# Two layer norms around a feed-forward: VectorE's normalizing step is given to ScalarE, and GpSimd makes the bias for it

**Profile.** One profiled execution on the slowest core, in us unless ns is written; L12 is line 12 of the kernel. 1 busy time (PEld: TensorE's weight loads), 2 busy tenths in 40 slices (PEclk: granted clock), 3 DMA queues, 4 the chain that ended last, 5 costly groups with the idle time before them and its releaser, 6 DMA issues.

```text
span 613.9 us, 10584 instructions
## 1 busy us (share of the span) xinstructions
PE 472.9 (77%) x3392; PEld 363.1 (59%) x3392; DVE 322.8 (53%) x1322; ACT 236.3 (38%) x476; POOL 270.3 (44%) x376
## 2 busy tenths in 40 slices
PE   4799999999989976787856664667999999997000
PEld 3477767667646643565635443346999988897000
DVE  5887786678553668799955432300222232322273
ACT  3555444544543332323232332242444443542043
POOL 7200000110001446356888875510466556566593
PEclk9899999999989987957797786878999999999655
DMA  8910000000000000000010121334322222221631
GB/s 285 358 34 18 19 18 1 2 1 1 2 1 0 2 1 0 2 0 19 18 35 32 58 66 57 102 110 139 112 72 78 81 71 77 80 64 38 231 129 68
DMA packets 23220, 38.08 MB, mean 62 GB/s; under 512 B 4384, under 2 KB 14880, under 8 KB 22912
## 3 DMA queue, kind: packets, MB, share of 16 engines
q1 hardware_dynamic: 13248, 23.78, 12.1%
q0 software_dynamic: 4544, 9.45, 4.6%
q10 hardware_dynamic: 5376, 4.20, 2.0%
HBM read 21.74 MB, written 15.66 MB: 61 GB/s over the span
## 4 chain that ended last, share of the span: by engine, by line
PE 54%; POOL 15%; DVE 12%; another core or an unknown queue 7%; issue 5%; ACT 4%; DMA 2%; POOLq 0%; DVEq 0%; ACTq 0%; SPq 0%
PE pQKV L883 6%; POOL xs L504 5%; PE pF L601 4%; PE pPK L792 4%; PE pPK L599 3%; PE pPQ L883 3%; PE pKV L676 3%; PE pPK L600 3%; PE pF L705 3%; PE pPK L601 3%; PE pF L599 3%; PE pF L600 2%; DVE MID L1098 2%; PE pQKV L845 2%
## 5 line engine op out<-in xcount | busy, mean ns | idle before, releaser
L566 POOL DMA_INDIRECT ys<-MID,PQT x78 | 75.8, 972 | 25.7 <-issue 25.7
L444 POOL TENSOR_TENSOR ve<-mv,eps 128x4 f32<-128x4 f32 x40 | 8.2, 206 | 176.1 <-DVE mv L1091 176.0
L504 POOL DMA_INDIRECT xs<-PL,SLOT x64 | 62.5, 976 | 18.6 <-issue 18.6
L1404 DVE TENSOR_SCALAR MID<-pQKV,PQT 128x128 f32<-128x128 f32 x40 | 12.2, 346 | 74.5 <-remote 46.2
L599 PE MATMUL pPK<-XFH,E1H 128*128 128x512 f16 x32 | 15.2, 475 | 40.5 <-ACT HT L1015 23.0
L792 PE MATMUL pPK<-ATX,w_s 128*128 128x512 f32 x64 | 37.3, 720 | 9.7 <-ACT HT L995 8.8
L448 POOL TENSOR_TENSOR rs<-ve,halves 128x4 f32<-128x4 f32 x40 | 40.7, 1017 | 3.1
L883 PE MATMUL pQKV<-E,HT 128*128 x320 | 39.2, 276 | 1.7 <-ACT HT L1047 1.1
L437 POOL TENSOR_TENSOR held<-halves 128x1 f32<-128x1 f32 x47 | 9.3, 197 | 67.9 <-DVE MID L1404 58.2
L883 PEld LDWEIGHTS pQKV<-E,HT 128*128 128x128 f32 x320 | 37.3, 192 | 2.4 <-issue 2.2
L883 PE MATMUL pPQ<-E,HT 128*128 x304 | 37.3, 276 | 0.8 <-DVE MID L1404 0.8
(11 more groups left out here) (256 smaller groups left out, 1319.0 us busy)
## 6 DMA issues: line engine op xcount, KB each, us to landing
PQT<-xs SPq DMA_DIRECT2D x39, 132.0 KB
PQT<-in_ew1T SPq DMA_DIRECT2D x1, 2304.0 KB, 9.7
E<-in_ew2T SPq DMA_DIRECT2D x1, 2304.0 KB, 10.3
X<-in_x SPq DMA_DIRECT2D x8, 256.0 KB, 6.1
HT<-in_ew1T SPq DMA_DIRECT2D x8, 256.0 KB, 4.2
sh<-PK ACTq DMA_DIRECT2D x8, 256.0 KB
PQT<-sh SPq DMA_DIRECT2D x8, 256.0 KB, 4.2
PQT<-ys SPq DMA_DIRECT2D x4, 512.0 KB
```

Of the source, the lines that this page charges most:

```text
L504: eng.indirect_dma_start(xs, bass.IndirectOffsetOnAxis(SLOT[:, g, t, a:a + 1], 0), PL[:, g, t, a, :], None).then_inc(s_scat[g], 16)
L566: eng.indirect_dma_start(ys, bass.IndirectOffsetOnAxis(XS[q][:, t, ID_AT:ID_AT + 1].bitcast(U32), 0), Y[q][:, t, :], None).then_inc(s_ysc[ ...
```

**Timings so far.**

- time, median of 3 runs: 615.32 us (615.24 to 616.12)
- the profiled execution's own time: 615.61 us
- its span in the profile: 613.9 us
- busy time in the span: PE 472.9, DVE 322.8, POOL 270.3, ACT 236.3 us
- mean clock granted to TensorE: 0.887 of full speed

**Reference program.**

```
x = x + LN(attn_ref(LN(x)))          # LN without gain and bias
x = x + LN(ffn_ref(LN(x)))

attn_ref(x):
  h  = performer_attention(x)
  x  = layernorm(x + h,  ln1_g, ln1_b)                 # norm 1
  h2 = gelu(x @ w1 + b1) @ w2 + b2                     # the feed-forward, 128 -> 512 -> 128
  return layernorm(x + h2, ln2_g, ln2_b)               # norm 2
ffn_ref(x):  shared expert on all tokens + 2 of 8 experts per token, weighted
```

**Change tried.** Norms 2 and 3 leave VectorE. ScalarE writes out = x * rs + nm with Identity, whose scale rs and bias nm are columns with one number per partition, and which takes the same 4 instructions for a group. The bias nm = -(mean * rs) comes from two more GpSimd operations of 128 x 4 behind each root. The stages stay as they were, so ScalarE's norms stand in its list between the copy of PL (stage 14) and X1T (stage 6).

```diff
+        nm = sb("nm", [P, 2, GB, T])
...
+            def neg_mean(j, n):
+                g = n % GB
+                pool.wait_ge(s_rs[j], 2 * n + 1)
+                eng.tensor_tensor(nm[:, j - 2, g, :], mv[:, j, g, :, 0], rs[:, j, g, :], ALU.mult).then_inc(s_ve, 1)
+                roots[0] += 1
+                pool.wait_ge(s_ve, roots[0])
+                eng.tensor_tensor(nm[:, j - 2, g, :], zeros[:], nm[:, j - 2, g, :], ALU.subtract).then_inc(s_rs[j], 1)
...
                 if k == 9:
                     rstd(2, n)
+                    neg_mean(2, n)
...
                 if k == 11:
                     rstd(3, n)
+                    neg_mean(3, n)
...
+            def norm_act(j, n, src):
+                g = n % GB
+                act.wait_ge(s_rs[j], 2 * n + 2)
+                for t in range(T):
+                    s = A(NY[n % 2][:, t * D:(t + 1) * D], src[:, t * D:(t + 1) * D], ACT.Identity,
+                          scale=rs[:, j, g, t:t + 1], bias=nm[:, j - 2, g, t:t + 1])
+                s.then_inc(s_no[j], 1)
+
             def stage(n, g, k):
+                if k == 10:
+                    if n >= 2:
+                        act.wait_ge(s_x1, n - 1)
+                    norm_act(2, n, R2)
+                if k == 12:
+                    norm_act(3, n, NY[n % 2])
...
-                if k == 10:
-                    if n >= 2:
-                        dve.wait_ge(s_x1, n - 1)
-                    norm(2, n, tiles(NY[n % 2]), R2)
-                if k == 12:
-                    norm(3, n, tiles(NY[n % 2]), NY[n % 2])
```

**Estimate beforehand.** A chain alternating between TensorE and VectorE bounds the four steps, then GpSimd's scatter stretch. From the profiled 615.61 us, 16.5 gained ahead and 2.6 lost to pairs give 601.7, against the median 601.4; stated as 601.5 (596.5 to 612).

**Outcome.** Change in run time: -1.5%.

The changed kernel takes **606.74 us** (median of 4 runs, 603.52 to 607.56) against 615.41 (4 runs, 615.24 to 616.12): ratio 0.9845, 95% interval 0.9813 to 0.9876. Timed once more in the first experiment, it gave 0.9829 [0.9769, 0.9888].

A forecast was written before the change was run, and what follows sets the result against it.

The forecast's parts named there:

- rival of the clock: TensorE still pauses each step, its clock stays down, L705 and L792 take as long as before: 605 us, chance 0.23.
- VectorE loses the norms: Each of four steps: about 3.0 us of norms go and X2's second half falls from 1.64 to 0.69; 4.0 us leave VectorE.
- Step 1: First profiled pipeline step: product starts at 214.5 instead of 217.71, 3.2 us earlier, plus 1.6 from TensorE's clock: -4.8 us.
- step 2: Second profiled pipeline step: VectorE's 4.0 us count in full, plus 2.2 from TensorE's clock: -6.2 us.
- Steps 3 and 4: Last two profiled pipeline steps: VectorE is the bound, so 4.0 us less each, with the clock left as it was.
- New waits: In the four steps, waits behind ScalarE's norms, for X1T and GpSimd's affine: 0.5 us per step, 2.0 in all.
- sign of being wrong: VectorE waiting for GpSimd ahead of the statistics of NY by more than 1 us a step would refute the prediction.
- The pairs: GpSimd's added pairs cost 0.5 us at step 4's end and 5 x 0.51 = 2.6 behind the first scatter, at most 4.2.
- The tail moves along: Behind the scatters, the tail moves with their end; ScalarE's store wait ends about 14 us earlier, 2.4 after the scatters pause.
- The affine gave back: Rival: VectorE waits up to 2 us per step for GpSimd's affine ahead of NY's statistics: 610.4 us, chance 0.13.
- X1T was late: X1T 1 us late at step 3's up-projection; as rival, late in every step, slower at 621.6 us, chance 0.08.
- GpSimd didn't become faster: Rival: norms leaving VectorE free GpSimd's scatters from its port lock, 8.5 us over four steps, 593 us; chance 0.06.

The follow-up runs named there:

- e1_again: The first experiment: the changed kernel timed and profiled once more with no edit; 608.01 us against 619.69 for the kernel before, ratio 0.9829.
- e12_no_affine: e2_early with both operations of GpSimd's affine (gain and bias of norm 2) left out for groups 0 to 4; 601.04 us, before 620.08.
- e10_x2_half: e2_early with X2's second operation (the bias addition on VectorE) left out for groups 3 to 6; 601.74 us, before 617.83.
- e2_early: Changed kernel, but ScalarE norms and GpSimd pairs only for norm 2 of groups 0-4, norm 3 of groups 0-3; VectorE normalizes the rest; 602.53 us, before 619.69.
- e8_double_pair: The changed kernel with GpSimd's pair made twice, four operations of the same values; 611.52 us, before 619.89.
- e9_no_bias: e2_early with the second operation of GpSimd's affine (the bias addition) left out for groups 0 to 4; 600.75 us, before 617.83.

**Why the prediction was right, and where its sum was off.**

Predicted 601.5 us (596.5 to 612), measured 606.74. The mechanism was the right one; some terms were mis-sized. In the profile the last root came 11.7 us earlier, where the sum had 13.9. The time by itself would mislead: 606.74 lies in the 604 to 608 that the prediction gave to its rival of the clock, and the trace shows that this rival didn't come. What put it there is 2.2 us that the sum lacked up to the last root, and the 3.2 us by which the median of the runs lies above the profiled one.

- **VectorE loses the norms; X2's half falls to 0.69.** Both as predicted: X2's half takes 0.69 in all four steps.
- **Step 1, -4.8, and step 2, -6.2.** Measured 18.22 to 13.75, -4.5, and 20.93 to 14.69, -6.2. The product started at 214.69 where 214.5 was said, held by the turned reciprocals. The clock's part came back in full.
- **Steps 3 and 4, 4.0 each.** They gave 2.8 and 3.0; here the sum missed most. That VectorE is the bound was right, and so was the size: without the affine beside VectorE (e12_no_affine) the two steps were 13.72 and 13.57 us long, 3.9 and 4.0 less than before. The sum had no term for what VectorE's later operations would stand beside once they come some 4 us earlier: the conversions met GpSimd's affine, which gave 1.0 us of each step back. There was hardly more than the 4.0 to win, as ahead of the product in step 3, and of the first residual in step 4, TensorE then sets the time (e10_x2_half).
- **New waits, 0.5 per step.** The terms and these waits gave step lengths of 13.9, 15.2, 14.1 and 14.1, 57.3 in all; measured are 57.83. That the whole is only 0.5 off is in part luck. The waits that were meant, VectorE's for the affine, were 0.59 and 1.46 us, and 0.7 of them counted; the other 2 us are the two conversions, which weren't meant. The 1.46 in step 2 is above the 1 us a step that the prediction named as a sign of being wrong; steps 3 and 4 had no such wait.
- **The pairs, 0.5 + 2.6.** They cost 0.93 and 3.76, 4.7 in all, and 4.7 is what e2_early took back. The spacing of 0.51 was right (a root of the stretch ended at 286.83, the operation behind its pair began at 287.34); the gaps in front of the scatters and the longer first scatter, 1 us and more, weren't in it. My upper bound of 4.2 for the five holds.
- **The tail moves along.** Shown up to the last scatter of the row (-11.7) and the store's wait (-12.3; it ended 1.8 us after the scatters paused, not 2.4), and for the profiled run to the end (-12.1). That other runs of the changed kernel took 3 us longer than the profiled one fits a tail of 191.9 instead of 187.9 us, as e1_again showed for one of them; for the others it is only argued.
- **Rivals.** The clock came back in steps 1 and 2, and in step 3 too (0.82 to 1.00), where the sum had left it as it was; in 4 it was 0.77 (0.68 in e8_double_pair, 1.00 in e9_no_bias) at 14.6 us all the same, so that it is off the path there. The affine gave back 2.7 us up to the first scatter (58.61 against 55.87 without it), most of it at the conversions and not at the statistics where the rival had it. X1T was late in one step, 3, by 0.8 us ahead of the up-projection, where 1 us was said. GpSimd didn't become faster in the scatters: with VectorE's norms beside them or not, 66.67 and 66.64 us.

**What to carry to other kernels.**

Work that is moved between engines should be moved only where the receiving engine isn't the bound, and a pipeline's bound can change halfway: here the same edit won 15.5 us ahead of the first scatter and lost 3.8 behind it, and half of the edit did better than all of it. An engine that is busy for 96% of a step (VectorE in steps 3 and 4 of the changed kernel) need not be its bound in every part of it: leaving out 0.69 us of its work made no step shorter. When an engine's operations come earlier, look for what they will then stand beside: here 0.17 us became 1.2, twice.

**What the hardware showed beside this.**

- A VectorE conversion of 128 x 8 numbers waited for the end of a GpSimd addition that had begun 0.06 us before it: 245.88 + 1.27 = 247.15 and 245.94 + 1.23 = 247.17. Alone it took 0.17. The Trainium skill (SBUF — State Buffer, SBUF: two separate sides) describes the port pair that GpSimd shares with some of VectorE's operations as an exclusive lock, held for the whole instruction by whichever comes first; these rows agree. Other VectorE instructions beside an affine were not held up: FIND_INDEX8 at 261.10, within the addition from 260.40 to 261.67, took 0.16 us, and 0.16 at 272.70 beside a scatter. The prediction had drawn on that section for GpSimd's side only.
- GpSimd started an indirect transfer 0.16 us after a `held` operation that followed a root, and 0.41 (once 0.73) after most of those that followed the pair; behind an IOTA it was 0.32 before and 0.41 with the change. The first of all scatters took 1.83 us behind two pairs, and 1.21 behind one root or behind four pairs. What decides either stays open.
